# One of the two banks of each accumulator pair is cleared by ScalarE, the other by a TensorE product of zeros after every batch

**Profile.** One profiled execution on the slowest core, in us unless ns is written; L12 is line 12 of the kernel. 1 busy time (PEld: TensorE's weight loads), 2 busy tenths in 40 slices (PEclk: granted clock), 3 DMA queues, 4 the chain that ended last, 5 costly groups with the idle time before them and its releaser, 6 DMA issues.

```text
span 1059.1 us, 14969 instructions
## 1 busy us (share of the span) xinstructions
PE 932.2 (88%) x5406; PEld 559.3 (53%) x5407; DVE 546.2 (52%) x1319; ACT 312.1 (29%) x441; POOL 24.3 (2%) x38
## 2 busy tenths in 40 slices
PE   5466665555999999999999999999999999899996
PEld 4365554444456566566445545554565455356454
DVE  8899997666357233256223323331333357534545
ACT  2225789997111110111212212211121234200000
POOL 3110000000000000000000000000000000000000
PEclk9567775555999999999999999999999999999998
DMA  5200000000000000000000000000000000000011
GB/s 133 78 5 10 5 5 5 5 7 5 21 23 23 8 1 1 18 21 25 23 1 1 1 15 1 1 1 15 1 1 23 13 14 22 12 2 1 11 27 32
DMA packets 21173, 16.27 MB, mean 15 GB/s; under 512 B 1404, under 2 KB 20306, under 8 KB 21122
## 3 DMA queue, kind: packets, MB, share of 16 engines
q1 hardware_dynamic: 20370, 14.09, 4.8%
q0 software_dynamic: 752, 1.47, 0.5%
HBM read 10.61 MB, written 4.79 MB: 15 GB/s over the span
## 4 chain that ended last, share of the span: by engine, by line
PE 81%; DVE 8%; ACT 5%; issue 4%; DMA 1%; ACTq 1%; DVEq 0%; SPq 0%
PE windows L1061 55%; PE windows L1018 7%; PE windows L1084 4%; PE windows L1085 4%; DVE arena L656 3%; ACT counts L1187 3%; PE windows L1092 3%; ACT windows L1193 2%; PE windows L1087 2%; PE windows L1086 2%; PE bank L1110 1%; PE windows L1095 1%; PE bank L1120 1%; ACTq L1185 0%; DMA counts<-in_dst 0%
## 5 line engine op out<-in xcount | busy, mean ns | idle before, releaser
L1061 PE MATMUL windows<-counts,arena 125*128 125x500 f16 (+1 forms) x3150 | 610.3, 352 | 5.4 <-DVE arena L740 2.9
L1061 PEld LDWEIGHTS windows<-counts,arena 125*128 125x128 f16 x3150 | 305.9, 97 | 286.9 <-issue 7.9
L1018 PE MATMUL windows<-arena 125*128 125x125 f16 x1088 | 113.9, 285 | 85.1 <-DVE arena L656 41.2
L656 DVE TENSOR_TENSOR arena<-arena 125x2000 f16<-125x2000 f16 x136 | 156.1, 1196 | 31.5 <-PE windows L1018 30.7
L1018 PEld LDWEIGHTS windows<-arena 125*128 125x128 f16 x1088 | 98.0, 131 | 100.2 <-DVE arena L656 78.2
L1187 ACT ACTIVATE counts<-windows 126x1000 f32 (+1 forms) x78 | 79.1, 1014 | 50.0 <-PE windows L1018 49.7
L772 DVE TENSOR_SCALAR arena<-bank 125x512 f16<-125x512 f32 (+1 forms) x21 | 13.3, 634 | 156.1 <-PE bank L1110 156.1
L1248 ACT ACTIVATE arena<-windows 128x500 f32<-128x500 f32 (+1 forms) x42 | 22.6, 538 | 209.2 <-PE windows L1087 129.3
L1193 ACT ACTIVATE windows<-arena 128x1000 f32<-128x1000 f32 x76 | 76.5, 1007 | 2.4
L810 DVE TENSOR_TENSOR arena<-windows,arena 125x512 f32<-125x512 f32 (+1 forms) x14 | 8.9, 634 | 86.8 <-PE windows L1095 86.8
L1084 PE MATMUL windows<-arena 128*128 128x500 f32 (+1 forms) x112 | 51.3, 539 | 1.8 <-DVE arena L837 1.7
(11 more groups left out here) (252 smaller groups left out, 703.5 us busy)
## 6 DMA issues: line engine op xcount, KB each, us to landing
arena<-in_x SPq DMA_DIRECT2D x1, 1562.5 KB
arena<-in_x SPq DMA_DIRECT2D x4, 250.0 KB
x<-arena SPq DMA_DIRECT2D x4, 250.0 KB
arena<-x SPq DMA_DIRECT2D x4, 250.0 KB
out<-arena SPq DMA_DIRECT2D x4, 250.0 KB
counts<-in_edges SPq DMA_DIRECT2D x1, 781.2 KB
edge_keys<-counts SPq DMA_DIRECT2D x1, 781.2 KB
gate_weights<-counts SPq DMA_DIRECT2D x1, 768.0 KB, 8.4
```

Source lines behind the costliest of these rows:

```text
L656: dve.tensor_tensor(LM[:, r, :, 0:P, :], IO2.rearrange("p (a n) k -> p a n k", a=1).broadcast_to([P, SB, P, 2]), key.rearrange("p (j a k) ...
L1018: pe.matmul(to[i], LM[:, r, i // 2, :, i % 2], LM[:, r, SB // 2 + i // 2, 0:WC, i % 2], start=False, stop=False, skip_group_check=True).th ...
L1061: i = pe.matmul(agg, part[:, k, :], AT[:, k, o_:o_ + m], start=k == 0 and q == 0, stop=k == NC - 1 and q == len(pin) - 1)
```

**Starting point.**

| | us |
|---|---|
| median of 3 runs | 1061.44 |
| the runs | 1061.31 to 1062.71 |
| the profiled execution's own time | 1060.91 |
| its span | 1059.1 |
| PE busy over the span | 932.2 (88%) |
| DVE busy | 546.2 (52%) |
| ACT busy | 312.1 (29%) |

**Reference program.**

```python
src = randint(0, 3125, (100000,))
dst = minimum((3125 * uniform((100000,)) ** 2.0).astype(int32), 99999)   # sorted; src follows it
edge_index = stack([src, dst])
agg = segment_sum(h[src_l] * norm[:, None], dst_l, num_segments=n)       # GCN; the SAGE and GRU layers sum h[src] likewise
x = _layernorm(x + _L0_gnn_ref(x, edge_index, ...))                      # then L1, L2, L3 in the same way
```

**Modification.** Each batch of products is followed by a wait and by one product of zeros, 128 x 128 by 512 columns, which overwrites the second bank of a pair of the ring. Which pair it is comes from the table: the entry that told how many pairs have been begun now carries, in its upper bits, the address of the pair that comes next in the ring, by five more small products per group of four rounds and five more short VectorE instructions in the setup. The product waits until all pairs but the last two begun have been kept (`win_kept` starts two higher, hence the changed constants). ScalarE's `clear` covers the first bank of a pair, 4 windows and 500 columns, and no longer all 8 windows and 1000 columns. Some small tiles are given other addresses.

```diff
@@ -549,6 +550,13 @@
             step(dve.tensor_scalar(MI, MI, QW - 1, None, ALU.bitwise_and))
             step(dve.tensor_scalar(QDW[:, 0:WT], MI, 0.0, None, ALU.is_equal))
 
+
+            step(dve.tensor_scalar(XG, IWF, 1.0 / (QW * RING), 1.0 / RING - 0.5 + 0.5 / (QW * RING), ALU.mult, ALU.add))
+            step(dve.tensor_scalar(XG, XG, ROUND, ROUND, ALU.add, ALU.subtract))
+            step(dve.scalar_tensor_tensor(XG, XG, float(QW * RING), IWF, ALU.mult, ALU.subtract))
+            step(dve.tensor_scalar(XG, XG, float(QW), -4.0 * PLACE * QW * RING, ALU.is_equal, ALU.mult))
+            step(dve.scalar_tensor_tensor(RGW[:, 0:WT], QDW[:, 0:WT], 4.0 * PLACE * QW, XG, ALU.mult, ALU.add))
+
             dve.wait_ge(S["vectors_in"], 16 * 6)
             dve.tensor_tensor(gb[:, 0:2], gb[:, 0:2], gb[:, 3:5], ALU.add)
             dve.scalar_tensor_tensor(mx[:, 0:2], bc, -1.0, bc, ALU.mult, ALU.max)
...
@@ -944,6 +952,7 @@
 
             def tables(g):
 
+
                 pe.wait_ge(S["cmp_done"], g + 1)
                 if not isinstance(g, int) or g > 0:
                     pe.wait_ge(S["tables_read"], g)
@@ -954,10 +963,11 @@
                 for t in range(WT):
                     pe.matmul(rows[:, :, RB:TW], ADW[:, t:t + 1], CMP[:, t, :].rearrange("p (r s) -> p r s", s=SR),
                               start=t == 0, stop=t == WT - 1, skip_group_check=True)
-                for t in range(WT):
-                    i = pe.matmul(rows[:, :, 0:RB], QDW[:, t:t + 1],
-                                  CMP[:, t, SB - 1:GS:SB].rearrange("p (r s) -> p r s", s=RB),
-                                  start=t == 0, stop=t == WT - 1, skip_group_check=True)
+                for w in (QDW, RGW):
+                    for t in range(WT):
+                        i = pe.matmul(rows[:, :, 0:RB], w[:, t:t + 1],
+                                      CMP[:, t, SB - 1:GS:SB].rearrange("p (r s) -> p r s", s=RB),
+                                      start=w is QDW and t == 0, stop=w is RGW and t == WT - 1, skip_group_check=True)
                 i.then_inc(S["tables_mm"], 1)
 
             def turn_keys(g):
@@ -992,6 +1002,7 @@
                               start=True, stop=False, skip_group_check=True)
             i.then_inc(S["zeroed"], RING)
             pe.sem_inc(S["slots_done"], SR)
+            pe.sem_inc(S["win_kept"], RING - 1)
             turn_keys(0)
 
             rounds_made = [0]
@@ -1000,6 +1011,7 @@
 
                 table = [pe.alloc_register(f"pe_table{rounds_made[0]}_{j}") for j in range(TW)]
                 pairs = [pe.alloc_register(f"pe_pairs{rounds_made[0]}_{j}") for j in range(RB)]
+                nexts = [pe.alloc_register(f"pe_next{rounds_made[0]}_{j}") for j in range(RB)]
                 rounds_made[0] += 1
                 pe.load(table[0:TW - SB], TABW[0:1, bass.ds((turn & (4 * GB - 1)) * TW, TW - SB)])
                 for r in range(RB):
@@ -1010,13 +1022,23 @@
                                                     out_of_modulus=4), 4 * WC)].bitcast(F32) for i in range(SB)]
                     for ap in to:
                         pe.lower_ap(ap)
-                    pe.reg_alu(pairs[r], table[r], 1, ALU.max)
+                    pe.reg_alu(nexts[r], table[r], -4 * PLACE, ALU.bitwise_and)
+                    clear = pe.snap(nexts[r], min_val=0, max_val=4 * PLACE * QW * (RING - 1), guaranteed_mod_val=0,
+                                    out_of_modulus=4 * PLACE * QW)
+                    pe.reg_alu(pairs[r], table[r], 4 * PLACE - 1, ALU.bitwise_and)
                     begun = pe.snap(pairs[r], min_val=1, max_val=NQ)
                     pe.wait_ge(S["hot_ready"], turn * RB + r + 1)
                     pe.wait_ge(S["zeroed"], begun)
                     for i in range(SB):
                         pe.matmul(to[i], LM[:, r, i // 2, :, i % 2], LM[:, r, SB // 2 + i // 2, 0:WC, i % 2],
                                   start=False, stop=False, skip_group_check=True).then_inc(S["slots_done"], 1)
+
+                    pe.wait_ge(S["win_kept"], begun)
+                    for h in range(1, 2):
+                        pe.matmul(places[:, bass.ds(clear + 4 * PLACE * QW // 2 * h, 2048)].bitcast(F32).rearrange(
+                                      "p (a b) -> p a b", a=4), ZZ,
+                                  ZZ.rearrange("p (a b) -> p a b", a=1).broadcast_to([128, 4, 128]),
+                                  start=True, stop=False, skip_group_check=True)
 
             with pe.Fori(0, groups) as g:
                 pe.wait_ge(S["tables_read"], g + 1)
@@ -1189,8 +1211,9 @@
                                ACT.Copy, scale=HALF).then_inc(S["win_kept"], 1)
 
             def clear(q, half):
-                act.wait_ge(S["win_kept"], q + 1)
-                act.activation(eight(half), ZR.rearrange("p (a b) -> p a b", a=1).broadcast_to([128, QW, WC]),
+                act.wait_ge(S["win_kept"], q + RING)
+                act.activation(eight(half)[:, 0:QW // 2],
+                               ZR.rearrange("p (a b) -> p a b", a=1).broadcast_to([128, QW // 2, WC]),
                                ACT.Copy).then_inc(S["zeroed"], 1)
 
             def upper(blocks):
```

More of the change, by code:

```diff
@@ L150, in build @@
         IDX = at(27684, 1, I32)
[L151 to L156, removed]
+        SBASE = at(27688, 1)
+        ZR = at(21456, 1)
+        RGW = at(27692, 6, F16, WP)
+        NRD = at(27704, 4, I32, 1)
+        PRE = at(27720, WT, F32, WP)
+        PCOL = at(27740, 1)
+        ZZ = at(27744, 128, F16)
         WCT = pre(0, 12 * D)
@@ L328, in _ @@
             sp.wait_ge(S["wc_kept"], 16)
-            sp.wait_ge(S["win_kept"], -(-FORE * P // (QW * W)))
+            sp.wait_ge(S["win_kept"], RING - 1 + -(-FORE * P // (QW * W)))
             sp.dma_start(DEGR[0], ATX[P:P + 1, :, 0:FORE * P]).then_inc(S["deg_in0"], 16)
-            sp.wait_ge(S["win_kept"], NQ)
+            sp.wait_ge(S["win_kept"], RING - 1 + NQ)
             sp.dma_start(DEGR[1], ATX[P:P + 1, :, FORE * P:N]).then_inc(S["deg_in1"], 16)
@@ L719, in _ @@
             step(dve.memset(EPSC, EPS))
-            dve.wait_ge(S["win_kept"], -(-FORE * P // (QW * W)))
+            dve.wait_ge(S["win_kept"], RING - 1 + -(-FORE * P // (QW * W)))
             for b in range(NB - 1):
@@ L748, in _ @@
             degrees(1)
-            dve.wait_ge(S["win_kept"], NQ)
+            dve.wait_ge(S["win_kept"], RING - 1 + NQ)
             loops(1, NB - 1)
```

**Predicted.** It took VectorE to bound counting early and ScalarE late. Late rounds save 10 to 16 us, early ones lose 1 to 5, setup and larger tables cost about 1: about -9 us, so 1052 us, range 1042 to 1066.

**After the run.** New time over old: 1.0463, so slower.

The kernel after takes 1111.05 us, the median of 4 runs (1108.88 to 1112.83), beside 1061.38 us (1060.78 to 1062.71) for the kernel before on the same chip: a ratio of 1.0463, 95% interval 1.045 to 1.0475. The prediction of 1052 us, faster, missed by 59 us and on the wrong side.

What follows compares the result with a forecast made beforehand.

Steps and rivals of the forecast that it cites:

- the late stretch: Counting stage from about 150 to 251 us, some 48 pairs: ScalarE was said to bound it, busy 46.7 of 50 us.
- ScalarE bounds the late stretch: Late counting: a pair falls from 2.02 to about 1.6 us with gaps, saving 20 us if ScalarE stayed the limit.
- The product of zeros costs TensorE its columns: TensorE's batches: 512 columns of zeros cost about 0.45 us a batch late or 0.25 us early.
- The sum of a late round: TensorE, late round at the low clock: 2.1 + 4 x 1.0 + 3 x 0.45 = 7.5 us, against 8.0 before.
- A new round costs about 2 us before its first product: TensorE at each round's start: about 2 us before the first product, read as table loading.
- the early stretch: Counting until about 150 us, bounded by VectorE: shorter waits for clears, but TensorE costs 1 to 5 us over some 20 rounds.
- TensorE's clock rises: Late counting: a busier TensorE gets a mixed clock, rounds take 6.6 to 7.2 us, saving 10 to 16 us over 12.
- The way to the other side that it named: Counting: low clock, TensorE limits both stretches, 20 early rounds 0.6 us longer, no late gain, about 1073 us; slower given 0.18.
- The new wait behind each batch has no cost: TensorE, behind each batch's products: the prediction gave the added wait no term of its own.

**Why the prediction was wrong.**

The main cause of the slowdown is the register work that the change adds to TensorE's instruction sequencer between two batches, 136 times. (The sequencer reads the engine's instruction stream, loads and computes addresses in registers, and hands the products to the array.) Five register instructions a batch, added without any product and without any wait, took the kernel with the halved clear from 1057.42 to 1093.12 us, 35.7 us of the 53.6 us between it and the kernel after (1111.05 us). The second cause is the wait behind each batch, which held the sequencer in the late stretch: with it, on top of the register work, the last 13 of the 33 intervals from round to round took 106.9 us in place of 96.8, although each batch had one register instruction fewer.

- **ScalarE bounds the late stretch, and halving its clear of each of 48 pairs of banks saves 48 x 0.42 = 20 us.** The bound was right and the term mis-sized. With the clear halved and nothing else changed the kernel was 4.5 us faster, ratio 0.9952. The clear fell from 1.01 to 0.59 us (the 500-column row of 0.54 us was close), but the next copy started only 0.21 us sooner for two pairs in three, and no sooner for the third, so a pair fell from 2.0 to 1.85 us and not to 1.6: ScalarE's own register load ahead of each copy and its loop end, hidden under the long clear, were now bare.
- **The product of zeros costs TensorE its columns, 0.25 to 0.45 us a batch.** This is the step that failed. The size of the array time was about right (on the chain that ended last one such product takes 0.22 or 0.43 us), but it was not the cost. With the product cut from 512 columns to 4, the kernel took 1109.61 us against 1111.05, though at a lower clock. With 500 columns of zeros a batch and none of the register work, the kernel with the halved clear went from 1057.42 to 1066.98 us. What cost was forming the product's address and unpacking its table entry. The sum of a late round (2.1 us for the load, 4 x 1.0 us for the batches, 3 x 0.45 us for the zeros) had no term for it. Within a round, consecutive batches came 0.45 us apart early before the change and 0.87 us after. Before, that register work hid under the eight products of a batch (24 products ran without a gap in 1.54 us); after, the array waited for it. The Trainium skill, "Trainium Architecture — The Big Picture", section "Inside one NeuronCore", says that each engine has its own instruction stream and its own sequencer; the trace agrees, with register instructions of TensorE and of ScalarE at times of their own, and it shows that such a stream can be the bound while its array idles.
- **A new round costs about 2 us before its first product, read as table loading.** This reading was right: the load is 1.87 us, and a smaller one of 0.59 us stands before the fourth batch. It should have been the start of a sum over the sequencer's work. The first 20 intervals took 5.3 us each before, and in one of them the sequencer needed 2.3 us from the start of the load to the first batch and 2.1 us to the fourth; little was left. After, they took 6.9 us, and the same two spans of one of them are 2.5 and 3.4 us. VectorE did bound the early stretch (48.6 us busy of 50), but TensorE's sequencer stood close behind it. The prediction gave that stretch 1 to 5 us of loss; it lost 32.3 us.
- **TensorE's clock rises, which makes late rounds 6.6 to 7.2 us.** The granted clock did rise, from 0.50 to 0.69 between 200 and 250 us, and it gained nothing: the last 13 intervals took 8.42 us each, and 8.46 us in the kernel with the product cut to four columns, whose clock stayed at 0.50.
- **The way to the other side that it named**, with TensorE as the limit in both stretches and 1073 us, had the right engine and even the words "with their register work". But it hung on a low clock and allowed 0.6 us for an early round; the measured loss there is 1.6 us, at a higher clock than before.
- **The new wait behind each batch has no cost.** The prediction had no term for it. The page after puts only 0.9 us of PE's idle time down to ScalarE's copy ahead of the product of zeros. The price stands elsewhere in the trace: the address instruction behind the wait ran at 265.4 and 267.4 us, just after ScalarE's copies had ended, and the loads of the next batch and of the next round only after it.

Open remains a rest. With the halved clear, the register work and the wait, but no product of zeros, the kernel took 1095.05 us, 16.0 us less than the kernel after. Between their profiled executions, whose spans are 12.8 us apart, 9.0 us lie in the first 20 intervals, of which about 7.5 us are the one register instruction fewer per batch, 2.6 us in the last 13, and 0.6 us ahead of the first round. Which part of what is left goes to issuing the product, to the five more table products per group or to the setup was not tested.

**What to carry to other kernels.**

Where a loop takes addresses from registers, sum the sequencer's time per turn (loads, register instructions, waits) from the trace by line, beside the busy times of the page, before anything is added to that engine: here five register instructions a batch, about 0.09 us each, cost 35.7 us, and 500 columns of zeros a batch cost 9.6 us. A wait in such a stream also delays every load and address computation behind it, and this profile showed 0.9 us of it, where the late rounds lost 10.1 us. And an instruction that is cut short saves only what its engine's own register work leaves of it: here a clear shortened by 0.42 us brought the next copy forward by 0.21 us or not at all.

**What the runs showed of the hardware.**

A load of 28 registers from SBUF took TensorE's sequencer 1.87 us and one of 8 registers 0.59 us, in all 34 rounds of every run. A plain register instruction (ALU_OP or MOVE) takes about 0.09 us from its start to that of the next, though its own record is only 0.03 to 0.04 us long; a merged one (FUSED_REGOPS) takes 0.10 us and more.

In the kernel whose product of zeros was cut from 512 columns to 4, one would expect most of the second bank to stay uncleared. In effect it did not: the result was right, while the kernel with the halved clear and no product of zeros computed a wrong one. The Trainium skill, "PSUM — Partial Sum Buffer", section "The four PSUM rules", says that a product with the start flag clears the written marks of the whole bank and not its data, so that the next product onto an unmarked element overwrites it. These two runs agree with it: by that rule all but 4 columns of the bank kept their old values until later products overwrote them. A product of 4 columns with the start flag was enough; the other 508 columns were not needed.
